# A new order in the second cross-attention, and rewritten last two layers, in a six-layer perceiver kernel

**Profile.** The page is one execution under the profiler, slowest core; times in us unless marked ns, Lnnn a source line. Parts: engine busy times, 40 slices in busy tenths (PEclk is TensorE's granted clock), DMA queues, the critical chain, the costliest instruction groups (busy, mean ns, idle before and its releaser), DMA issues.

```text
span 468.9 us, 6918 instructions; the slowest of 8 cores (462.5 to 468.9 us)
## 1 busy us (share of the span) xinstructions
PE 380.3 (81%) x2425; PEld 294.9 (63%) x2425; DVE 323.0 (69%) x713; ACT 240.9 (51%) x489; POOL 162.5 (35%) x219
## 2 busy tenths in 40 slices
PE   0599959796989898887769989999968896954676
PEld 0598625464777676664659979976745583733466
DVE  0899979798867889975346666566769847647352
ACT  0687766887758557513225646355448826222221
POOL 0354457845922066910001313026334523020100
PEclk9999979999999999997798999999999999967589
DMA  7994420000030004200058445060294200000000
GB/s 226 348 337 161 134 90 1 0 2 1 22 158 0 3 10 195 94 1 1 0 168 325 181 157 196 29 226 3 47 256 121 79 0 0 1 0 1 1 0 22
DMA packets 8642, 42.20 MB, mean 90 GB/s; under 512 B 2592, under 2 KB 3360, under 8 KB 5664
## 3 DMA queue, kind: packets, MB, share of 16 engines
q1 hardware_dynamic: 8320, 41.50, 26.8%
q10 hardware_dynamic: 288, 0.27, 0.2%
HBM read 40.32 MB, written 1.44 MB: 89 GB/s over the span
## 4 chain that ended last, share of the span: by engine, by line
PE 51%; DVE 21%; ACT 10%; issue 6%; DMA 6%; POOL 3%; SPq 3%; ACTq 0%; DVEq 0%; POOLq 0%
PE ps L196 8%; PE ps L197 7%; PE ps L198 7%; PE ps L807 5%; PE ps L537 3%; DVE kn_sums L1032 2%; PE ps L529 2%; PE ps L1357 2%; DMA lu_index<-L_idx 2%; DMA l1x_rkr<-key_norm_scratch 2%; ACT l1x_prob L725 2%; PE ps L1682 2%; DVE ex_h L1671 2%; POOL l0x_ctx L613 2%; DMA l0x_last_key<-ctx_last 1%
## 5 line engine op out<-in xcount | busy, mean ns | idle before, releaser
L1032 DVE TENSOR_REDUCE kn_sums<-kn_squares 128x4 f32<-128x512 f32 (+1 forms) x68 | 42.2, 675 | 10.5 <-ACT kn_squares L1024 10.2
L1024 ACT ACTIVATE kn_squares<-ps 128x512 f32<-128x512 f32 (+1 forms) x68 | 40.2, 599 | 16.6 <-PE ps L198 11.7
L172 POOL TENSOR_TENSOR ex_rest<-ex_loaded,ex_head 128x256 fp32r<-128x256 f32 x36 | 27.7, 798 | 41.9 <-ACT ex_head L1527 41.4
L214 POOL TENSOR_TENSOR rstd_all<-veps_all,minus_half 128x1 f32<-128x1 f32 x12 | 7.0, 581 | 90.4 <-DVE veps_all L208 90.3
L787 PE MATMUL ps<-ctxT,QO 128*128 128x257 f32 x128 | 33.9, 396 | 2.0 <-DVE l1x_mx L633 1.3
L344 POOL TENSOR_SCALAR lu_pair<-lu_low_bit,lu_difference,lu_table 128x536 f32<-128x536 int32 x18 | 21.1, 1175 | 29.1 <-DVE lu_pair L361 29.1
L196 PE MATMUL ps<-kn_wk_head,kn_ctx_head 128*128 128x512 f32 (+1 forms) x68 | 29.2, 429 | 0.3 <-ACT kn_squares L1024 0.3
L725 ACT ACTIVATE l1x_prob<-l1x_prob,l1x_nb,rq 128x257 f32<-128x257 f32 x32 | 18.9, 592 | 20.1 <-DVE l1x_nb L636 20.1
L197 PE MATMUL ps<-kn_wk_rest,kn_ctx_head 128*128 128x512 f32 (+1 forms) x68 | 27.9, 411 | 0.0
L787 PEld LDWEIGHTS ps<-ctxT,QO 128*128 128x128 f32 x128 | 22.3, 189 | 8.8 <-issue 3.7
L198 PE MATMUL ps<-kn_wk_head,kn_ctx_rest 128*128 128x512 f32 (+1 forms) x68 | 27.3, 402 | 0.0
(11 more groups left out here) (331 smaller groups left out, 1111.9 us busy)
## 6 DMA issues: line engine op xcount, KB each, us to landing
ex_loaded<-L_experts SPq DMA_DIRECT2D x8, 1152.0 KB, 5.9
l1x_rkr<-key_norm_scratch SPq DMA_DIRECT2D x32, 128.5 KB, 4.3
sa_wqkv_loaded<-L_wqkvT SPq DMA_DIRECT2D x1, 2560.0 KB, 27.2
s_wo<-L_Wo SPq DMA_DIRECT2D x1, 2048.0 KB, 19.5
sa_wo<-L_woT SPq DMA_DIRECT2D x1, 2048.0 KB, 7.8
lw_wo<-L_Wo SPq DMA_DIRECT2D x1, 2048.0 KB, 18.0
l1q_wq<-L_WqT SPq DMA_DIRECT2D x1, 2048.0 KB, 7.8
s_wqT<-L_WqT SPq DMA_DIRECT2D x1, 1536.0 KB, 13.3
```

Source lines behind the costliest of these rows:

```text
L172: return eng.tensor_tensor(rest.bitcast(F32R), src, head, ALU.subtract)
L1024: eng.activation(self.squares[n % self.RING][0:m, :], self.pl.ps[0:m, self.bank(n), :], ACT.Square).then_inc(s["squared"], 1)
L1032: eng.tensor_reduce(self.sums[0:m, c, a * GQ:(a + 1) * GQ], self.squares[n % self.RING][0:m, :].rearrange("p (h d) -> p h d", h=GQ), AX.X, ...
```

**Old kernel.**

| what | value |
|---|---|
| median of 2 runs | 471.92 us (470.25 to 473.58) |
| the profiled execution | 470.73 us |
| its span on the slowest core | 468.9 us |
| TensorE matmul busy | 380.3 us (81%), 2425 matmuls |
| VectorE busy | 323.0 us (69%) |
| ScalarE busy | 240.9 us (51%) |
| GpSimd busy | 162.5 us (35%) |
| chain that ended last | TensorE 51%, VectorE 21%, ScalarE 10%, issue 6%, DMA 6% |
| granted TensorE clock, slowest core | 0.944 |

**Computes.**

```python
# 4th: cross-attention, 16 heads of 128, q and k normalised, softmax over 257 keys
x = x + L1_xattn(layernorm(x), ctx)
# 5th: a block of its own
h = x * rsqrt(mean(x*x) + 1e-5) * attn_norm_w        # x here is layernorm(x)
qkv = quantised(h) @ ternary(qkv_w).T                # 16 heads of 16, rope on q and k
ctx = causal softmax attention in blocks of 4 rows   # S = 32, 8 blocks
x1 = x + quantised(ctx) @ ternary(o_w).T
hn = x1 * rsqrt(mean(x1*x1) + 1e-5) * ffn_norm_w
gate, val = split(hn @ ffn_up_w.T)                   # 512 each
x = x_in + x1 + quantised(silu(gate) * val) @ ternary(ffn_down_w).T
# 6th: gate, up (688) and down, weights looked up in a table of 16
x = x + (silu(layernorm(x) @ Wg.T) * (layernorm(x) @ Wu.T)) @ Wd.T
```

**Modification.** In the second cross-attention the scores of batch 6 are issued ahead of tile 0's projection, and VectorE scales that batch by its inverse sums before it adds the projection. Query sums of squares are taken one head later. In the fifth layer the root mean square of the normalised row is computed from the variance, and a new quantise_times multiplies by the root after the maximum; the rotation reads q and k from PSUM; the feed-forward norm's root is applied to the gates and in the quantisation; the two residual additions are joined. In both last layers products start on the heads before the rests are ready (heads_first). The sixth layer applies its standard deviation behind the products and is cut into parts of 384 and 304 columns. The orders of all engines are rewritten to match.

```diff
+def heads_first(eng, out, a, b, rest_made, start=True, stop=True):
+
+    r = [[[x.bitcast(F32R) for x in y] for y in z] for z in (a, b)]
+    last = len(r[0][0]) - 1
+    for k in range(last + 1):
+        for j in range(2):
+            eng.matmul(out, r[0][0][k], r[1][j][k], start=start and k == j == 0, stop=False)
+    eng.wait_ge(*rest_made)
+    for k in range(last + 1):
+        mm = eng.matmul(out, r[0][1][k], r[1][0][k], start=False, stop=stop and k == last)
+    return mm
...
@@ -687,12 +700,13 @@
                 maxima(b + 1, 1)
             if meanwhile:
                 meanwhile.vector(eng, b, 1)
-            if tail and b == PART_AT[0] + 1:
-                tail().vector_first(eng)
             if b + 1 < B:
                 inverse(b + 1)
-            if b in PART_AT:
+            if masked and b in PART_AT:
                 add(0, b - PART_AT[0])
+            if tail and b == PART_AT[0] + 1:
+                add(0, 0)
+                tail().vector_first(eng)
             if meanwhile:
                 meanwhile.vector(eng, b, 2)
         if tail:
...
@@ -809,15 +823,12 @@
 
         scores(0)
         for b in range(B):
-            if b + 1 < B:
+            if b + 1 < B and (masked or b != PART_AT[0] + 1):
                 scores(b + 1)
             if tail and b == B - 2:
                 tail().tensor_first(eng)
             if b > 0:
                 products(b - 1)
-            if tail and b == B - 2:
-                tail().tensor_second(eng)
-
             if masked and b in PART_AT:
                 n = b - PART_AT[0]
                 project(0, n * NH // len(PART_AT), (n + 1) * NH // len(PART_AT), n)
@@ -833,10 +844,13 @@
                     mm = eng.transpose(out, e, pl.ident[:, :])
             mm.then_inc(sm["turned"], 1)
             if not masked and b in PART_AT:
+                scores(b + 2)
                 project(0, 0, NH, 0)
-        products(B - 1)
+            if tail and b == B - 2:
+                tail().tensor_second(eng)
         if tail:
             tail().tensor_keys_ahead(eng)
+        products(B - 1)
         project(1, 0, NH, len(PART_AT), tail().tensor_values_ahead if tail else None)
...
+                if h in (4, 8, 12, NH - 1):
+
+                    m = (h - 1) // 4
...
-                if h % 4 == 3:
-                    m = i * 4 + h // 4
-                    eng.wait_ge(s["sq"], k + 1)
+                if h in (4, 8, 12, NH - 1):
+                    m = (h - 1) // 4
+                    eng.wait_ge(s["sq"], 4 * m + 4)
...
+def quantise_times(eng, src, root, rounded, st, sem, n, ready, rooted):
+
+    eng.tensor_reduce(st[:, 2:3], src, AX.X, ALU.max, apply_absolute_value=True).then_inc(sem, 1)
+    eng.wait_ge(sem, n + 1)
+    eng.wait_ge(*rooted)
+    eng.tensor_scalar(st[:, 0:1], st[:, 2:3], root, 1e-5, ALU.mult, ALU.max).then_inc(sem, 1)
+    eng.wait_ge(sem, n + 2)
+    eng.reciprocal(st[:, 1:2], st[:, 0:1]).then_inc(sem, 1)
+    eng.wait_ge(sem, n + 3)
+    eng.tensor_scalar(st[:, 3:4], st[:, 1:2], root, 127.0, ALU.mult, ALU.mult).then_inc(sem, 1)
+    eng.wait_ge(sem, n + 4)
+    eng.tensor_scalar(rounded, src, st[:, 3:4], MAGIC, ALU.mult, ALU.add).then_inc(ready, 1)
...
+            eng.tensor_scalar(pl.rs2[:, c], pl.mv[:, t, 1:2], 1.0 + EPS, EPS * EPS, ALU.mult, ALU.add).then_inc(s["pow2"], 1)
+            eng.scalar_tensor_tensor(out=h[p][:, :], in0=pl.x[:, t, :], scalar=pl.mv[:, t, 0:1], in1=wn[:, :],
+                                     op0=ALU.subtract, op1=ALU.mult).then_inc(s["ln"], 1)
+
+        def rms_quantise(t, p):
+            eng.wait_ge(s["ln"], t + 1)
+            quantise_times(eng, h[p][:, :], pl.rs2[:, t:t + 1], hr[p][:, :], st[p], s["q1"], t * NQT, s["hq"], (s["pow2"], POW * t + 2))
+            eng.tensor_scalar(fac[p][:, :], st[p][:, 0:1], pl.deq[:, 0:1], 1.0 / 127.0, ALU.mult, ALU.mult).then_inc(s["fac"], 1)
...
+        def rotate(t, p, lo, hi, turned):
+            n = hi - lo
+            eng.wait_ge(s["fac"], t + 1)
+            eng.wait_ge(s["qkv"], 2 * t + 1)
+            raw = bank(t, 0)[:, lo * D:hi * D].rearrange("p (h a e) -> p h a e", a=2, e=E // 2)
+            turned_cos, turned_sin = (x[p][:, lo * H:hi * H, :, :] for x in (rc, rsn))
+            whole = lambda x: x.rearrange("p h a e -> p h (a e)")
+            eng.scalar_tensor_tensor(out=whole(turned_cos), in0=whole(raw), scalar=fac[p][:, 0:1],
+                                     in1=cos[:, None, :].to_broadcast([P, n * H, E]), op0=ALU.mult, op1=ALU.mult).then_inc(s["turns"], 1)
             for a in range(2):
-                eng.tensor_tensor(rsn[p][:, :, a, :], qk[:, :, 1 - a, :],
-                                  sin[:, None, a * 8:a * 8 + 8].to_broadcast([P, 2 * H, 8]), ALU.mult).then_inc(s["turns"], 1)
-            eng.wait_ge(s["turns"], 3 * t + 3)
-            eng.tensor_tensor(f(qk), f(rc[p]), f(rsn[p]), ALU.add).then_inc(s["rot"], 1)
+                eng.scalar_tensor_tensor(out=turned_sin[:, :, a, :], in0=raw[:, :, 1 - a, :], scalar=fac[p][:, 0:1],
+                                         in1=sin[:, None, a * 8:a * 8 + 8].to_broadcast([P, n * H, 8]),
+                                         op0=ALU.mult, op1=ALU.mult).then_inc(s["turns"], 1)
+            eng.wait_ge(s["turns"], turned + 3)
+            eng.tensor_tensor(R[p][:, lo:hi].rearrange("p n h a e -> p (n h) (a e)"), whole(turned_cos), whole(turned_sin),
+                              ALU.add).then_inc(s["rot"], n)
...
-            eng.wait_ge(s["rs"], t + 1)
-            eng.scalar_tensor_tensor(out=hn[p][:, :], in0=pl.x1[:, t, :], scalar=pl.rs3[:, t:t + 1], in1=wn[:, :],
-                                     op0=ALU.mult, op1=ALU.mult).then_inc(s["hn"], 1)
+            eng.wait_ge(pl.x1_made, t + 1)
+            eng.tensor_tensor(hn[p][:, :], pl.x1[:, t, :], wn[:, :], ALU.mult).then_inc(s["hn"], 1)
...
+            eng.wait_ge(s["added"], t + 1)
+            eng.scalar_tensor_tensor(out=pl.x[:, t, :], in0=bank(t, 2)[:, 0:D], scalar=fac[p][:, 0:1], in1=pl.x[:, t, :],
                                      op0=ALU.mult, op1=ALU.add).then_inc(s["res"], 1)
             eng.wait_ge(s["res"], t + 1)
-            eng.tensor_tensor(pl.x[:, t, :], pl.x[:, t, :], pl.x1[:, t, :], ALU.add).then_inc(s["added"], 1)
-            eng.wait_ge(s["added"], t + 1)
             tile_stats(pl, eng, t)
...
-            layer_norm(pl, eng, 5, t, xn[p][:, :]).then_inc(s["xn"], 1)
+            eng.tensor_scalar(xn[p][:, :], pl.x[:, t, :], pl.mv[:, t, 0:1], None, ALU.subtract).then_inc(s["xn"], 1)
...
     def vector(self, eng):
         att, ffn, last = self.pieces("vector", eng)
+        att["norm"](1, 1)
+        att["rms_quantise"](1, 1)
         att["residual"](0, 0)
-        att["norm"](1, 1)
+        ffn["norm"](0, 0)
+        att["centre"](1, 1)
         ffn["mean_square"](0, 0)
-        att["rms_quantise"](1, 1)
-        ffn["norm"](0, 0)
+        att["rotate"](1, 1, 1, 2, 3)
+        att["rotate"](1, 1, 0, 1, 6)
         ffn["hT_rest"](0, 0)
-        att["rotate"](1, 1)
-        ffn["gated"](0, 0)
-        ffn["gated_quantise"](0, 0)
         att["scores"](1, 1)
         att["score_sums"](1, 1)
         att["maxima"](1, 1)
+        ffn["gated"](0, 0)
         att["weights"](1, 1)
         att["weigh"](1, 1)
         att["context_quantise"](1, 1)
+        ffn["gated_quantise"](0, 0)
+        ffn["together"](0, 0)
+        att["residual"](1, 1)
+        ffn["norm"](1, 1)
+        ffn["together"](1, 1)
+        ffn["hT_rest"](1, 1)
+        ffn["mean_square"](1, 1)
         ffn["residual"](0, 0)
-        att["residual"](1, 1)
-        ffn["mean_square"](1, 1)
         last["norm"](0, 0)
-        ffn["norm"](1, 1)
-        last["xT_rest"](0, 0)
-        ffn["hT_rest"](1, 1)
         ffn["gated"](1, 1)
         ffn["gated_quantise"](1, 1)
+        last["xT_rest"](0, 0)
         ffn["residual"](1, 1)
-        last["gated"](0, 0)
         last["norm"](1, 1)
+        last["gated"](0, 0, 0)
         last["xT_rest"](1, 1)
-        last["hT_rest"](0, 0)
-        last["gated"](1, 1)
+        last["gated"](0, 0, 1)
+        last["hT_rest"](0, 0, 0)
+        last["gated"](1, 1, 0)
+        last["hT_rest"](0, 0, 1)
+        last["gated"](1, 1, 1)
+        last["hT_rest"](1, 1, 0)
+        last["hT_rest"](1, 1, 1)
         last["add"](0, 0)
-        last["hT_rest"](1, 1)
         last["add"](1, 1)
...
@@ -2805,30 +2852,36 @@
         att["turn_h"](1, 1)
         att["project"](1, 1)
         ffn["turn_h"](0, 0)
+        att["shift"](1, 1)
         ffn["gates"](0, 0)
         ffn["ups"](0, 0)
-        att["shift"](1, 1)
-        ffn["turn_g"](0, 0)
-        ffn["down"](0, 0)
         att["turn_c"](1, 1)
         att["output"](1, 1)
-        last["turn_x"](0, 0)
+        ffn["turn_g"](0, 0)
         ffn["turn_h"](1, 1)
+        ffn["down"](0, 0)
         ffn["gates"](1, 1)
         ffn["ups"](1, 1)
-        last["gates"](0, 0)
+        last["turn_x"](0, 0)
         ffn["turn_g"](1, 1)
-        last["ups"](0, 0, (0,))
```

(113 more changed lines are left out.)

109 lines of the change are left out of this document (50 added, 59 removed).

**Predicted.** The last stages were taken as bound by a chain of dependent operations, TensorE filling some gaps. Terms summed to 14.5 us, less 2.5 for new waits and the clock: 471.9 less 12 is 460 us, range 453 to 466.

**Effect.** Run time went down by 2.6%.

| what | before | after |
|---|---|---|
| median of all runs | 473.38 us (10 runs) | 459.82 us (11 runs) |
| ratio of undisturbed runs | 1 | 0.9736, 95% interval 0.9704 to 0.9767 |
| span of the slowest core in the profiled execution | 468.9 us | 458.0 us |
| TensorE matmul busy | 380.3 us (81%) | 380.2 us (83%) |
| VectorE busy | 323.0 us (69%) | 324.9 us (71%) |

The medians hold disturbed runs too, which the ratio leaves out. The kernel is 2.6% faster. TensorE has as much work as before and VectorE 1.9 us more, so what went is idle time on the chain.

The account below looks back on a forecast made before the run.

Parts of the forecast that it names:

- the term of the last layer: Last layer: joined addition 0.4, final norm without its root 1.0 and layer halves 2.0, together 3.4 us.
- the term of the feed-forward: Tile 1's feed-forward rows no longer wait for the root; with heads first, 1.5 us net to the gated product.
- Scores ahead of the projection: Second cross-attention: the seventh batch's scores go before tile 0's projection, so its vector steps run beside it; 4.5 us.
- The power out of tile 1's way: Between tile 1's statistics and normalised rows: one power instead of two, beside the product and the maximum; 1.5 us.
- Tile 1's attention ahead of tile 0's products: Tile 1's keys turn and shift ahead of tile 0's gates; of about 7 us, 3 counted.
- The wait that was named: VectorE waits for tile 0's ups before tile 1's weights, giving back part of about 7 us; 3 us counted net.
- the term that had been counted the other way: TensorE's clock may stay low with fewer fillers; part of the 2.5 us taken off, shared with new waits.
- the joined addition: Tile 1, end of the feed-forward: the separate addition at 450.06 goes away, saving 0.4 us.
- the final norm: The final norm runs without its root, saving another 1.0 us.
- the halves: Last layer in halves: tile 1's down product follows tile 0's before the final addition; 2.0 us.
- Query sums a head later: Query stage: moving the sums one head later may remove a wait of about 1 us; 0.6 counted.
- The way to the other side: VectorE stalls at tile 0's gated product, clock stays half through the last layer: 473 us; within 2% had chance 0.24.

**Why the prediction was right.**

460 us was forecast, with 453 to 466 as the range; 459.82 us was measured, at a ratio of 0.9736 (0.9704 to 0.9767), which is 0.975 in the forecast. The whole was met more closely than its parts: the term of the last layer was far too large, the term of the feed-forward too small, and the two errors, 1.9 and 1.7 us, nearly cancelled. That is luck.

**The main cause.** The kernel is faster because a chain of small dependent steps in its last 85 us became shorter, with as much work as before. From tile 0's addition of the projection to the last addition, the mean of the 8 cores went from 84.43 to 72.06 us. With the attention's old order and the rewritten last two layers the kernel took 462.97 us (ratio 0.9802) and that part 75.29 us, 9.1 less than before; the attention's order gives the other 3.2. So the rewritten last layers are about three quarters of the gain. About 1.4 of the 12.4 us came through TensorE's clock and not through shorter steps, 1.0 at the gates and ups and 0.4 in the last layer, as told below.

**Scores ahead of the projection: 4.5 us forecast, 3.75 measured.** The stretch from tile 0's addition to tile 1's went from 27.89 to 24.14 us. The mechanism was right, but it isn't the order's alone: put into the old kernel by itself it gave 1.65 us, and the rewritten layers with the old order 0.24. Together they give 3.75, and the rows name two reasons, which were not tested apart: VectorE's first rows of the fifth layer, with one power less on their way, no longer hold up the last batch's maxima (4.0 us behind the projection, 5.6 without the rewriting), and the rotation no longer waits for ScalarE's copy (0.98 us).

**The power out of tile 1's way: 1.5 us forecast, 1.60 measured** (4.90 to 3.30 us), the same on all cores.

**Tile 1's attention ahead of tile 0's products: 3 us forecast, 2.34 measured** (21.10 to 18.76 us from rows to residual). Seven us of gain with four given back was the forecast; 5.00 came (11.60 to 6.60 us from rows to scores), 2.35 went back, and 0.30 went into a residual that starts later. The wait that was named, VectorE's for tile 0's ups, is there on every core: 1.35 to 2.61 us, and 0.69 us more for the gated product behind it. Beside it runs a path that was not named and ends 0.15 to 0.17 us later on all 8 cores: ScalarE's silu, a table load of 1.28 us, and the exponential. Shortening one of the two alone would give almost nothing. The Trainium skill, "ScalarE: Activation LUTs", section "What ACT_TABLE_LOAD costs", gives about 1283 ns for the load itself and another 1380 ns for a drain; the trace agrees on the load, and the exponential started 0.02 us behind its end, so that no drain is seen here. With tile 0's products ahead of tile 1's shift again, the scores came 3.48 us later, the wait between maxima and exponentials' sum was 0.32 us, and the kernel took 459.04 us, no more than with the change. So the earlier shift brings 1.13 us in the trace and nothing that a time shows; another 1.21 (21.10 to 19.89 us) come from what stayed changed there. Most likely this is tile 0's quantisation, which moved behind tile 1's context into the time in which TensorE projects it; it was not put back alone.

**The feed-forward without its root and with heads first: 1.5 us net up to the gated product forecast, 3.18 measured** (9.24 to 6.06 us). The root gave 1.82 (2.75 to 0.93 us from residual to rows); forecast were 1.5. From the rows to the first product it takes 0.35 us less, where 0.4 had been counted for the start on the heads, although tile 0's down product now stands in that gap. The remaining 1.02 us is TensorE's clock, the term that had been counted the other way: gates and ups took 4.81 us at a granted clock of 0.62 before, and 3.79 at 0.83 after. With the rows waiting for the root again the stretch took 9.22 us, and the gates and ups 4.47 at 0.68. The Trainium skill, "TensorE: Matmul & The Clock Gate", Part 1, says that the throttled state is the default and that activity releases it; the trace agrees in so far as TensorE was busy for 4.00 of the 10 us ahead of these products after the change, and for 2.67 of 10 before. But 58 matmuls that nothing reads, put into that phase of the old kernel, kept the clock full only until the products began, which then took 4.71 us at 0.64. And on two cores of the kernel after, with the same queue, the products took 4.76 us at 0.63, as long as before. That the clock's 1.0 us comes from the fuller queue is thus argued, not shown; a part of it can be chance.

**The last layer: 3.4 us forecast (0.4 for the joined addition, 1.0 for the final norm, 2.0 for the halves), 1.49 measured** (21.29 to 19.80 us from tile 1's gated product to the last addition). This is the term that was mis-sized most, and even the 1.49 holds 0.4 us of clock. Before, the clock fell to half on the way (mean 0.92) on all 8 cores; after, on six of them (0.91), and stayed at full on two. With the fall the stretch took 21.22 to 21.33 us before and 20.05 to 20.24 after. Without it, it took 19.76 to 19.79 us in the old kernel with the 58 added matmuls, on the five cores where the clock stayed at full, and 18.68 to 18.70 after. So the change itself gives 1.1 to 1.2 us at either clock. At full clock 0.87 of it lie ahead of the transposes of tile 1's normalised row (6.76 to 5.89 us behind the end of the gated product), where the joined addition and the norm without its root act and 1.4 had been forecast. Only 0.2 lie behind (12.32 to 12.10 us), where the halves act and 2.0 had been forecast: they did remove two pauses of TensorE, 0.28 and 1.11 us, but the new order leaves more of TensorE's work there, and it is busy without a pause to the end. The forecast took tile 1's chain as the limit up to the last addition; behind those transposes the limit is TensorE's work.

TensorE also stands idle for 2.57 us ahead of that point, since the new order puts the transposes of tile 1's quantised product ahead of the sixth layer's first products. With these moved ahead of the transposes the whole stretch took 18.78 us, 1.02 less as a mean, but 18.76 to 18.81 against 18.68 to 18.70 on cores with the same clock. The moved work was not in the way: tile 1's chain sets when the work behind it can start. The gain was the fall of the clock, which came on none of the 8 cores.

The forecast had taken 2.5 us off its sum of 14.5 for waits that the new orders create and for the clock. The five terms above make up 13.9 us of the forecast and 12.4 us as measured, so that 1.5 of the 2.5 were used. The clock, for which a part was meant, helped instead of hurting.

**Query sums a head later: 0.6 us forecast.** The query stage, from its first product's input to its last copy, is 1.69 us shorter as a mean of the cores (27.24 to 25.55). From that input to tile 0's addition, the query stage and the attention together, it went from 68.47 to 67.25 us as a mean, with cores between 65.0 and 69.1. The three kernels with the old query code take 68.2 to 68.5 us there and the five with the new 66.3 to 67.9, so about 1.3 us arrive at that addition. How much of it reached the end is open: the stages ahead of it move by as much from execution to execution.

The way to the other side, a stalled VectorE queue with a clock at half level through the last layer, did not come. The stall was there (2.67 us), but smaller than what it stood against, and in the last layer the mean clock was 0.91 on six cores and 1.00 on two.

**What to carry to other kernels.**

When two tiles share one queue per engine, move a tile's steps ahead and then look for what now ends last on the other engines: here VectorE's wait for a product, with ScalarE's table load beside it, took back 2.35 of 3.48 us. Apply a scale behind a product, or inside the next step that needs it, when its root is on the chain: 1.6 and 1.8 us came from two such places, where adding rows had given 1.5 for each. In the last microseconds ask at which point the limit changes from the chain to an engine's work: a step shortened behind that point gives little (0.2 us of 2.0 here), and an idle time filled ahead of it gives nothing by itself. Compare cores at the same granted clock before a gain is put down to an order: here 1.02 us of such a gain was one fall of the clock that did not come.

**What was not expected of the hardware.**

- In one execution of one program the same gates and ups took 3.23 us on one core and 4.76 on two others, at granted clocks of 0.96 and 0.63, while the part of the chain ahead of them (24.13 to 24.16 us) was equal on all cores. A term that holds such products can't be forecast closer than about 1.5 us for one core.
- TensorE's clock stayed at full through 11 us with added matmuls and pauses, and fell to half about 0.7 us into the dense products behind them, on the core read. In the 5.8 us up to these products TensorE had been busy for 3.23 us.
- In the last layer one fall to half cost 1.4 to 1.5 us, and it came on some cores of an execution and not on others: the same stretch took 18.68 to 18.70 us at a mean clock of 1.00 and 20.05 to 20.24 at 0.91.
- The exponential started 0.02 us after the end of its table load.
